# The last gathered tile of every layer-1 body comes by 128 single-row transfers from two queues

**Profiler page.** One profiled execution on the slowest core, in us unless ns is written; L12 is line 12 of the kernel. 1 busy time (PEld: TensorE's weight loads), 2 busy tenths in 40 slices (PEclk: granted clock), 3 DMA queues, 4 the chain that ended last, 5 costly groups with the idle time before them and its releaser, 6 DMA issues.

```text
span 8540.5 us, 114672 instructions
## 1 busy us (share of the span) xinstructions
PE 5226.3 (61%) x26549; PEld 4028.8 (47%) x26549; DVE 3564.5 (42%) x13889; ACT 1110.3 (13%) x1838; POOL 6182.8 (72%) x6510
## 2 busy tenths in 40 slices
PE   4887888888878888887844444444444444444444
PEld 3555655555556656555634433333333333333333
DVE  6344444333443443443444334333333333333336
ACT  2222222222222222222210000000000000000001
POOL 2777777777777777777657777777777777777773
PEclk9998989899988999999955555555555555555555
DMA  5333333333333333334332222222222222222222
GB/s 159 95 79 77 79 77 78 79 79 79 78 78 78 79 80 79 79 87 104 86 92 67 65 65 65 53 53 53 53 53 53 53 53 53 53 53 53 53 53 71
DMA packets 393173, 613.42 MB, mean 72 GB/s; under 512 B 171379, under 2 KB 248927, under 8 KB 392223
## 3 DMA queue, kind: packets, MB, share of 16 engines
q0 software_dynamic: 206336, 422.99, 19.8%
q1 hardware_dynamic: 186784, 189.85, 8.1%
HBM read 576.45 MB, written 35.92 MB: 72 GB/s over the span
## 4 chain that ended last, share of the span: by engine, by line
POOL 59%; issue 22%; PE 8%; DMA 5%; DVE 2%; POOLq 1%; SPq 1%; DVEq 0%; ACT 0%; ACTq 0%
POOL rows_ring L449 59%; PE bank L907 3%; DMA rows_ring<-p_table,idx 3%; PE bank L969 3%; DMA idx<-in_src_ring 2%; PE bank L966 1%; PE bank L904 1%; PE bank L1031 1%; POOLq L443 0%; SPq L330 0%; DVE acc L629 0%; DVE xq L629 0%; DVE acc L614 0%; POOLq L445 0%; DVE acc L717 0%
## 5 line engine op out<-in xcount | busy, mean ns | idle before, releaser
L449 POOL DMA_INDIRECT rows_ring<-p_table,idx x3224 | 3071.2, 953 | 1145.4 <-issue 1085.9
L780 DVE TENSOR_TENSOR acc<-acc,bank 128x128 f32 x6448 | 1817.0, 282 | 4842.5 <-PE bank L907 4832.1
L449 POOL DMA_INDIRECT rows_ring<-h_table,idx x3224 | 3058.7, 949 | 1026.8 <-issue 982.1
L907 PE MATMUL bank<-onehot,rows_ring 128*128 128x128 f32 x6448 | 1646.7, 436 | 2330.1 <-DMA rows_ring<-h_table,idx 2329.9
L907 PEld LDWEIGHTS bank<-onehot,rows_ring 128*128 128x128 f32 x6448 | 1415.7, 323 | 2560.8 <-issue 2371.2
L783 DVE TENSOR_SCALAR onehot<-iota,dloc,coef 128x128 f32<-128x128 f32 x6448 | 2310.4, 362 | 20.3 <-ACT coef L503 18.3
L907 PEld LDWEIGHTS bank<-wmat,work 128*128 128x128 f32 x7248 | 1091.2, 217 | 48.0 <-DVE acc L848 9.5
L907 PE MATMUL bank<-wmat,work 128*128 128x128 f32 x7248 | 1088.3, 301 | 11.7 <-DVE acc L848 10.1
L969 PE MATMUL bank<-work,we_sb 64*128 64x512 f32 x1612 | 978.3, 689 | 0.0
L966 PE MATMUL bank<-ident,rows_ring 128*128 128x128 f32 x3224 | 543.6, 294 | 659.7 <-DMA rows_ring<-p_table,idx 654.5
L907 PE MATMUL bank<-onehot,work 128*128 128x128 f32 x6448 | 934.0, 292 | 0.5 <-DVE onehot L783 0.3
(11 more groups left out here) (118 smaller groups left out, 837.6 us busy)
## 6 DMA issues: line engine op xcount, KB each, us to landing
work<-in_edge_t SPq DMA_DIRECT2D x403, 256.0 KB
rows_ring<-p_table,idx POOLq DMA_INDIRECT x3224
rows_ring<-h_table,idx POOLq DMA_INDIRECT x3224, 2.5
idx<-in_src_ring SPq DMA_DIRECT2D x404, 8.0 KB, 1.6
ht_rows<-rows_ring SPq DMA_DIRECT2D x25, 256.0 KB, 2.4
p_table<-rows_ring SPq DMA_DIRECT2D x25, 256.0 KB, 2.5
work<-ht_rows SPq DMA_DIRECT2D x25, 256.0 KB, 2.6
h_table<-work SPq DMA_DIRECT2D x25, 256.0 KB, 2.3
```

What stands on the lines that cost most here:

```text
L449: pool.indirect_dma_start(out=rows_ring[:, 16 * h + G * k + j, :], out_offset=None, in_=table[:, :], in_offset=bass.IndirectOffsetOnAxis(a ...
L780: dve.tensor_tensor(win, win, ps_agg[k % 2][:, j * P:(j + 1) * P], ALU.add).then_inc(added, 1)
L907: ins = pe.matmul(tiles(dst)[t], left[t], right[t] if isinstance(right, list) else right, start=bias is None and n == 0, stop=n == len(pai ...
```

**Timings so far.**

- median of 3 runs: 8554.17 us (8553.83 to 8555.97)
- profiled execution, its time and its span: 8543.13 us, 8540.5 us
- POOL busy: 6182.8 us (72%)
- PE busy: 5226.3 us (61%)
- DVE busy: 3564.5 us (42%)
- ACT busy: 1110.3 us (13%)
- chain that ended last: POOL 59%, issue 22%, PE 8%, DMA 5%
- mean busy share of the 16 DMA engines in most of layer 1: two tenths
- median from issue to landing: a gather from `h_table`, an index load: 2.5 us, 1.6 us
- TensorE products of one group (8 matmul records) at 5800 us: 2.07 us

**Task.**

```python
src, tgt = (edge_index[0], edge_index[1])
seg_max = jax.ops.segment_max(edge_weight, tgt, num_segments=N)
ew = jnp.exp(edge_weight - seg_max[tgt])
denom = jax.ops.segment_sum(ew, tgt, num_segments=N)
alpha = ew / denom[tgt]
agg = jax.ops.segment_sum(alpha[:, None] * x[src], tgt, num_segments=N)
```

**Modification.** In layer 1 the 32nd tile of every full body is no longer gathered by GpSimd. A new input, `src_last`, holds its 128 source nodes. SP takes the first 64 rows and ScalarE the other 64: each loads its 64 indices into one partition, reads them four at a time into registers, and issues one transfer of one row (512 bytes) for each, into a new buffer `last_rows` of one tile. There is one such buffer, so the rows of a body are fetched only once TensorE has finished the sums of the body before. SP does this after the index loads of the body, ScalarE ahead of its own work of the body in the first 25. TensorE waits for both halves ahead of the body's last group.

```diff
+        last_rows = sb("last_rows", [P, P])
...
+        last_idx = {by: rowk[0:1, n * P:n * P + P // 2].bitcast(I32) for n, by in enumerate(("sp", "act"))}
...
+        def load_last_idx(eng, by, i):
+            at = (P // 2) * (by == "act")
+            eng.dma_start(last_idx[by], src_last[ds(i, 1), at:at + P // 2]).then_inc(S["last_idx_for_" + by], 16)
+
+        def fetch_rows(eng, kind, by, i, following=True):
+
+            eng.wait_ge(S["last_idx_for_" + by], 16 * i + 16)
+            eng.sem_inc(S[by + "_turns"], 1)
+            if later(i):
+                eng.wait_ge(S["sums1_in_psum"], 8 * i)
+                eng.sem_inc(S[by + "_turns"], 1)
+            for q in range(0, P // 2, G):
+                _, nodes = nc.values_load_multi_w_load_instructions(
+                    last_idx[by][0:1, q:q + G], engines=[kind], min_val=0, max_val=N - 1,
+                    skip_runtime_bounds_check_because="sources are nodes")
+                for j in range(G):
+                    row = (P // 2) * (by == "act") + q + j
+                    eng.dma_start(last_rows[row:row + 1, :], h_table[ds(nodes[j], 1), :]).then_inc(S["last_rows_by_" + by], 16)
+            if following:
+                load_last_idx(eng, by, i + 1)
...
                 for k in range(4) if turn is not None else ():
-                    sp.wait_ge(s_rows[layer][4 * h + k], 64 * turn)
+                    landed = 48 if layer and (h, k) == (1, 3) else 64
+                    if landed < 64:
+                        sp.sem_inc(S["sp_turns"], 1)
+                    sp.wait_ge(s_rows[layer][4 * h + k], landed * turn)
...
-                if later(c):
-                    for half in range(2):
-                        load_idx(1, 2 * c + half, half, c)
-
+                body1(c)
+
+            def body1(i, following=True):
+                if later(i):
+                    load_idx(1, 2 * i, 0, i)
+                    load_idx(1, 2 * i + 1, 1, i)
+                if not isinstance(i, int) or i < NBODY:
+                    fetch_rows(sp, mybir.EngineType.SP, "sp", i, following)
+
+            load_last_idx(sp, "sp", 0)
             pairs(sp, beside1, lag=2)
-            with sp.Fori(NBATCH + 2, NPOOL) as i:
-                for h in range(2):
-                    load_idx(1, 2 * i + h, h, i)
+            with sp.Fori(NBATCH + 2, NBODY - 1) as i:
+                body1(i)
+            body1(NBODY - 1, following=False)
+            body1(NBODY)
...
+                        fetched = layer and (h, k) == (1, 3)
+                        for j in range(G - 1 if fetched else G):
...
+            load_last_idx(act, "act", 0)
+
             def self_part(c, h, i):
+                fetch_rows(act, mybir.EngineType.Activation, "act", c)
                 act.wait_ge(S["h2_turned"], c + 1)
                 if later(c, 2):
                     act.wait_ge(S["self_in_psum"], c - 1)
@@ -567,6 +607,9 @@
                 act.activation(self_out[h], ps_m2[h][:, :], ACT.Copy).then_inc(S["self_ready"], 1)
 
             pairs(act, self_part)
+            with act.Fori(NBATCH, NBODY - 1) as i:
+                fetch_rows(act, mybir.EngineType.Activation, "act", i)
+            fetch_rows(act, mybir.EngineType.Activation, "act", NBODY - 1, following=False)
...
-                        pe.wait_ge(s_rows[1][k], 64 * i + 64)
+                        landed = 48 if k == 7 else 64
+                        pe.wait_ge(s_rows[1][k], landed * i + landed)
+                        gathered = [rows_ring[:, G * k + j, :] for j in range(G)]
+                        if k == 7:
+                            pe.wait_ge(S["last_rows_by_sp"], 16 * P // 2 * i + 16 * P // 2)
+                            pe.wait_ge(S["last_rows_by_act"], 16 * P // 2 * i + 16 * P // 2)
+                            gathered[G - 1] = last_rows[:, :]
                         pe.wait_ge(S["onehot1_ready"], g + 1)
                         if later(g, 2):
                             pe.wait_ge(S["sums1_added"], 4 * g - 4)
-                        products(ps_agg[slot][:, :], [([rows_ring[:, G * k + j, :] for j in range(G)], tiles(onehot[:, slot, :]))]).then_inc(S["sums1_in_psum"], 1)
+                        products(ps_agg[slot][:, :], [(gathered, tiles(onehot[:, slot, :]))]).then_inc(S["sums1_in_psum"], 1)
...
+        "src_last": c(src_pad[:NBODY * 32 * P].reshape(NBODY, 32, P)[:, -1, :]),
```

More of the change, by code:

```diff
@@ L51, with gnn @@
 BS = ["b_msg", "b2", "b_apply", "b_self", "b_nb", "gamma", "beta"]
-def gnn(nc, x, edge_t, src_ring, dst_halo, dst_tiles, tile_base, weight_flat, mats, we, rows, out):
+def gnn(nc, x, edge_t, src_ring, src_last, dst_halo, dst_tiles, tile_base, weight_flat, mats, we, rows, out):
     p_table = nc.dram_tensor("p_table", (NP, P), F32, kind="Internal").ap()
@@ L161, in gnn @@
         names = """weights_loaded counts_in_loaded soft_in_loaded tile_arrays_loaded pad_zeroed constants_made
-            vector_order pool_order pool_turns vector_turns
+            vector_order pool_order pool_turns vector_turns sp_turns act_turns
+            last_idx_for_sp last_idx_for_act last_rows_by_sp last_rows_by_act
             bias_ready var0_ready root0_ready normed0_ready normed0_turned ht0_ready p_in_psum p_ready
@@ L447, in gather @@
                             break
-                        for j in range(G):
+                        fetched = layer and (h, k) == (1, 3)
+                        for j in range(G - 1 if fetched else G):
                             pool.indirect_dma_start(
@@ L557, in _ @@
             rounds(act, table_h2, 4)
+            for h in range(4):
+                act.wait_ge(S2["h2_stored"][h], 16 * used(4, h))
+            load_last_idx(act, "act", 0)
             def self_part(c, h, i):
+                fetch_rows(act, mybir.EngineType.Activation, "act", c)
                 act.wait_ge(S["h2_turned"], c + 1)
@@ L1042, in _ @@
             rounds(pe, neighbours, 4)
-_ARGS = ["x", "edge_t", "src_ring", "dst_halo", "dst_tiles", "tile_base", "weight_flat", "mats", "we", "rows"]
+_ARGS = ["x", "edge_t", "src_ring", "src_last", "dst_halo", "dst_tiles", "tile_base", "weight_flat", "mats", "we", "rows"]
 def kernel(x, src, dst, edge_attr_64, edge_weight, L0_gnn_W_msg_w, L0_gnn_W_msg_b, L0_gnn_W_msg2_w, L0_gnn_W_msg2_b,
```

**Estimate beforehand.** GpSimd's gathers were taken to set layer 1's pace, with the added row fetches and index loads just fitting beside them. From 8554 us, less 125 for removed gathers, plus 15 for slips: 8444 us, range 8422 to 8760.

**After the run.** Run time went up by 2.8%.

The changed kernel took 8791.22 us (median of 8 runs, 8786.7 to 8799.27) where the kernel before took 8555.05 us beside it: a ratio of 1.0277, 95% interval 1.0265 to 1.0288. It is slower by 236 us; 111 us less was forecast.

What follows compares the result with a forecast made beforehand.

Steps and rivals of the forecast that it cites:

- The gain: Layer 1, GpSimd: one gather fewer in each of 100 bodies, 1.25 us each, saves 125 us if nothing else bounds.
- The cost of a row: SP and ScalarE, 64 transfers each: 343/4 + 410 = 0.496 us a row, 31.7 us for 64.
- its margin: SP's next index load: ready near 38.4 us, wanted at 38.8; 0.01 us more a row would use up the 0.4 us.
- The loop through the index load: SP loads GpSimd's next indices behind its 64 issues, near 38.4 us; over two bodies, half any further excess is lost per body.
- the 38.8 us that the forecast rests on: Layer 1 body: GpSimd, with 31 gathers of 1.25 us, wants its next indices at 38.8 us.
- The 15 us set aside for slips: Added 15 us for index-load slips, ScalarE's side of the first 25 bodies, and restarts of longer loops.
- The way to the other side: Row fetching bounds the body: at 0.65 us a row, body 46.1 us, time about 9150 us; chance of slower 0.32.

**Why the prediction was wrong.**

The forecast was 8444 us, 111 us faster; measured were 8791 us, 236 us slower.

**The gain was right.** The prediction took 125 us for a hundred gathers of 1.25 us. With all 12,800 single-row transfers kept, but from constant addresses and without register loads, the kernel took 8432.8 us against 8558.2 before: 125 us less.

**The cost of a row was mis-sized, and this is the main cause.** The prediction put a row at 0.496 us and 64 rows at 31.7 us, from a four-value register load of 343 ns seen on VectorE, 75 ns of address work and 335 ns of issue. In the changed kernel the load takes 563 ns on SP and 588 ns on ScalarE, the address work 66 ns, the issue 228 ns (213 on ScalarE, but some 450 behind each load), and on SP 130 ns a row lie between the instructions: 0.565 us a row, 36.2 us for 64 on SP and 36.8 on ScalarE. Two errors of the sum (an issue priced too high, gaps not priced) nearly cancelled; the load did not. The prediction itself said that its margin was 0.01 us a row, and the miss is 0.07. When 8 of the 64 rows of each engine came by one transfer, which brought SP's fetch to 32.2 us and ScalarE's to 34.4, the kernel took 8557.5 us against 8548.6 before beside it: 227 of the 236 us of the loss were gone. The Trainium skill, "DMA: Bandwidth & Descriptors", section "Latency and other measured facts", gives a floor of about 600 ns for a `tensor_load`; the medians of 563 and 588 ns here lie just under it, the 343 ns on VectorE far under it.

**The loop through the index load was reckoned too short.** SP loads GpSimd's next indices behind its rows. The prediction gave 2.1 us from the last row to the landed indices; the trace has 3.7 us (6540.32 - 6536.66), with the load of SP's own indices and 0.8 us at the turn of the loop between. It gave 4.6 us from GpSimd's last gather to the next rows; the trace has 5.7 us in the same body (6541.63 - 6535.97). With the measured row the prediction's own sum would have given (4.6 + 36.2 + 2.1 + 31 x 1.25) / 2 = 40.8 us a body, 2.0 us over the 38.8 us that the forecast rests on; the other 0.9 us of the measured 41.7 is what this path was short of. Measured: 5.7 + 36.2 + 3.7 + 31 x 1.25 = 84.4 us over two bodies, 42.2 each in this body, 41.7 on average. With SP's fetch brought to 32.2 us the body was 39.5 us, and with the first index load also put in the midst of the rows 38.8.

**The 15 us set aside for slips was far too little.** Each of the first 25 bodies took 44.8 us where 38.8 were expected, 150 us in all. There a load and a store (1.2 us) and 2.85 us at every second body's loop turn stand ahead of SP's index load, and ScalarE's rows wait for its copy of TensorE's own product. Neither is the only bound: moving that copy alone behind the next rows brought 15 us, and taking all single rows from ScalarE left 43.7 us. In both kernels GpSimd still waited for indices in 24 of these bodies. How the rest of the 150 us divides was not tried.

**The way to the other side was named, with a wrong reason in part.** It said that a row might cost more because two queues of tiny transfers hinder each other, or because long code is fetched anew. The first is refuted: without ScalarE's single rows SP's load took 556 ns in place of 563, and its 64 rows 35.6 us in place of 36.2. The second is borne out as a small part: at each of ten turns of its longest loop SP stood still for 2.4 to 2.7 us, with one packet of the instruction queue in each pause, and with constant addresses, where the code is shorter, the same turns took 0.24 to 0.27 us without a packet. Over short turns SP's pauses add up to some 22 us, and ScalarE's to as much; how much of that the whole time took over was not tried.

So the main cause of the 236 us is the issuing sequencers' time for 64 data-dependent addresses, 36 us, in two loops of 41 to 42 us that are both longer than the 40.06 us of 32 gathers. With the address making removed, and the long code with it, the body fell to 38.9 us.

**What to carry to other kernels.**

Price a data-dependent transfer on the engine that will issue it, from start to start and not by adding durations, and count the register load in full. Work that is moved to an idle engine can still set the pace where its result and its next start form a loop with others: add up the loop, all that the engine does between included, and compare it with the body that it must fit into. Where two loops of nearly one length share a term, shortening one alone shows little (an index load issued earlier brought 28 us, a copy put later 15), and shortening the shared term shows it at once (4.0 us less of issue a body on SP and 2.4 on ScalarE brought 227 us).

**What the runs showed of the hardware.**

- A register load of four values from SBUF took 563 ns on SP and 588 ns on ScalarE (medians), and 343 ns on VectorE in the kernel before, from another buffer. Why they differ was not tried.
- ScalarE's issue of a single row took 213 ns (median), but some 450 ns where it was the first behind a load; SP's took 228 ns, and 265 behind a load.
- At the turn of a loop whose body holds two fetches of 64 rows, SP stood still for 2.38 to 2.67 us and ScalarE for 2.35 to 2.63, with one packet of the instruction queue in each pause. With one fetch in the loop, or with constant addresses, SP's turn took 0.24 us.
- Single-row transfers of 512 bytes with constant addresses went out every 0.30 us on SP and on ScalarE at the same time, and GpSimd's gathers kept their 0.94 us and 0.30 us gaps beside them. The Trainium skill, "DMA: Bandwidth & Descriptors", section "Issuing engines are not separate DMA queues", says that issuing from several engines saves only the sequencer's time, "usually small relative to the DMA itself". The first half agrees with the runs here: SP issued its 64 rows in 36.2 us beside ScalarE's 64 and in 35.6 us without them. The second is the page's word for the usual case. Here, with rows this small, the sequencer's time was what counted: 36.2 us of each 41.7 us body, and with it about halved the kernel went from 236 us slower to 125 us faster.
- SP's single-row issue lasted 228 ns, against 335 ns for its 128-partition index load in the kernel before.
